# The spreading matmul of the routed MoE stages, with all 128 weight rows instead of 64

## The chip, the cores and the metric

One core of one Trainium2 chip runs the whole program. The metric is the device time of one execution in microseconds, as the median of several runs; lower is better. Beside it stands a profiled execution: one run recorded by the hardware profiler, with every instruction of TensorE (PE; its weight loads are PEld), VectorE (DVE), ScalarE (ACT), GpSimd (POOL) and the DMA queues.

## The reference

The program is a chain of six residual stages on 16 x 256 = 4096 tokens of width 128: an MoE with 8 experts of which each token takes one ("ff0"), softmax attention ("at"), the same MoE again, then a routed MoE ("ff1"), linear attention with a decaying memory ("la"), and the routed MoE again. The change concerns the two "ff1" stages. Each starts with a layer norm and then computes, with 32 real and 8 empty experts of inner width 64, of which a token takes 6:

```python
scores = jax.nn.softmax(x @ classifier_weight.T, axis=-1)
_, topk_idx = jax.lax.top_k(scores + e_score_correction_bias[None, :], K)
topk_w = jnp.take_along_axis(scores, topk_idx, axis=1) * SCALE
w_full = zeros((T, E_T)).at[arange(T)[:, None], topk_idx].add(topk_w)
out0 = x * w_full[:, E_R:].sum(axis=-1, keepdims=True)
# then for each of the 32 experts, with its weight we per token:
gate, up = jnp.split(x @ Wgu.T, 2, axis=-1)
y = jax.nn.silu(gate) * up @ Wd.T
out = out + we[:, None] * y
```

## The kernel before, in words

Every engine has its own program, written out by hand; semaphores order them. Matrices in f32 are split into two f16 halves, a high and a low part, and a product is three matmuls: high by high, high by low, low by high.

In an "ff1" stage every token goes through every expert, and the routing weight, zero for most, is multiplied in. Two experts of inner width 64 lie side by side on 128 partitions, so there are U1 = 16 expert pairs. The 4096 tokens are taken in CHUNKS = 8 chunks of 512. A stage is thus 8 x 16 = 128 steps; the step with chunk c and pair k has the running number u = 16c + k. `f1_chunks` writes the first four and the last four steps of a chunk out and loops over the rest, and gives the same order to TensorE, ScalarE and VectorE.

A step's work, by engine:

- TensorE (`f1_pe`), in step u: wait until VectorE's t2 of unit u is done; then `hidden` of unit u+2, six matmuls (three of wg by tokens into PSUM bank b, three of wu into bank 2+b; lines 860 to 862), with b = u mod 2; then `weights` of unit u+2 (line 866), one matmul of the constant `sel1` by the transposed routing weights `wT` into bank 4+b, which puts each expert's weight on the 64 partitions of that expert; then wait for VectorE's low part of unit u-1, and `down` of unit u-1, three matmuls into the accumulator bank 6 (lines 878 to 880).
- ScalarE (`f1_act`): Silu of the gate (line 932), when `weights` of the unit is done; then the high f16 part of the product of the unit before (line 921).
- VectorE (`f1_dve`): t1 = up x gate (line 970), the low f16 part of the unit before (line 946), t2 = t1 x spread routing weight (line 979).

Once per chunk, in the steps behind its end, ScalarE copies the accumulator to yT (line 925, ahead of the Silu of the next chunk's step 2, once the last down matmul is done), TensorE turns it back by four transposes (line 886), VectorE adds it to X (line 953, in step 12 of the next chunk) and, in the first of the two stages, takes the new row statistics (line 332, step 13) and prepares the next layer norm in steps 1 to 3 of the last chunk (lines 347 to 353).

Ahead of the first step lies the routing. VectorE (`f1_route_dve`) takes the maximum and subtracts it (lines 771, 772), waits for ScalarE's exponential (line 812), normalises (from line 774), finds the top 8 and marks them (784 to 788), and writes `wsplit`: for each of 32 token tiles 32 high parts and 32 low parts in f16 (lines 791, 793). TensorE (`f1_route_pe`) turns each tile of `wsplit` by a matmul with the identity (line 824), and ScalarE copies the result from PSUM to `wT` (line 815), in eight copies of 512 tokens. Meanwhile GpSimd (`f1_pool`) makes two passes over X (line 807) for the empty experts. `sel1` is a 128-row constant of which rows 64 to 127 are zero; rows e and 32+e hold ones for the 64 columns of expert e. Region R is one SBUF buffer that the stages share; `wT` is its last 8 KB.

Of the kernel before, what the change touches and what calls it, by code (L numbers as in the profile page):

```python
# [16 lines left out]
ACT = mybir.ActivationFunctionType  # L17
# [3 lines left out]
F16 = mybir.dt.float16  # L21
I32 = mybir.dt.int32

P = 128
TOKENS = 4096
TILES = TOKENS // P
CHUNK_T = 4
CHUNKS = TILES // CHUNK_T
CW = CHUNK_T * P
# [11 lines left out]
E1R, E1T, TOPK1 = 32, 40, 6  # L41
# [17 lines left out]
def macaron(nc, t, out, stages):  # L59
    with ExitStack() as ctx:  # L60
        def sb(name, shape, dt=F32):
            return ctx.enter_context(nc.sbuf_tensor(name, shape, dt))
# [3 lines left out]
        def S(name):  # L66
            if name not in sems:
                sems[name] = ctx.enter_context(nc.semaphore(name))
            return sems[name]

        PS = ctx.enter_context(nc.psum_tensor("PS", [P, 8, 512], F32))
# [11 lines left out]
        ident16 = sb("ident16", [P, P], F16)  # L83
# [19 lines left out]
        const16 = {n: sb(n, [P, w], F16) for n, w in CONST16.items()}  # L103
# [50 lines left out]
        take = region()  # L154
# [10 lines left out]
        take = region()  # L165
# [19 lines left out]
        take = region()  # L185
        lg, s2, s3 = (take([TILES, E1T]) for _ in range(3))
        top8 = take([TILES, 8])
        wsplit = take([TILES, 2 * E1R], F16)
        r4 = take([4, TILES])

        wT = R[:, (REGION - 2 * TOKENS) // 4:].bitcast(F16)
# [10 lines left out]
        take = region()  # L202
# [15 lines left out]
        take = region()  # L218
# [36 lines left out]
        def loaded(eng, *names):  # L255
            for n in names:
                eng.wait_ge(load_sem(n), 16 * (len(LOAD_GROUPS[group[n]]) if n in group else 1))
# [66 lines left out]
        def link(v, ins):  # L324
            links[0] += 1
            ins.then_inc(S("dve_link"), 1)
            v.wait_ge(S("dve_link"), links[0])
# [45 lines left out]
        def cols(c, w=CW):  # L373
            return bass.ds(c * w, w)
# [390 lines left out]
        def f1_route_dve(v, n):  # L765
            def bc(a):
                return a.unsqueeze(2).broadcast_to([P, TILES, E1T])

            loaded(v, "eb")

            link(v, v.tensor_reduce(r4[:, 0, :], lg, AX.X, ALU.max))
            v.tensor_tensor(lg, lg, bc(r4[:, 0, :]), ALU.subtract).then_inc(S("f1_shift"), 1)
            v.wait_ge(S("f1_exp"), n + 1)
            link(v, v.tensor_reduce(r4[:, 1, :], s2, AX.X, ALU.add))
            link(v, v.reciprocal(r4[:, 2, :], r4[:, 1, :]))

            if n == 0:
                v.tensor_scalar(plain["eb"][:, :], plain["eb"][:, :], H_SCALE, None, ALU.mult)
            link(v, v.tensor_scalar(r4[:, 2, :], r4[:, 2, :], H_SCALE, None, ALU.mult))
            link(v, v.tensor_tensor(s3, s2, bc(r4[:, 2, :]), ALU.mult))  # L780

            link(v, v.tensor_tensor(lg, s3, plain["eb"][:, :].unsqueeze(1).broadcast_to([P, TILES, E1T]), ALU.add))
            for k in range(TILES):
                ins = v.max(top8[:, k, :], lg[:, k, :])
            link(v, ins)
            link(v, v.memset(top8[:, :, TOPK1:8], HUGE))
            for k in range(TILES):
                ins = v.match_replace(s2[:, k, :], top8[:, k, :], lg[:, k, :], TAKEN)
            link(v, ins)
            link(v, v.scalar_tensor_tensor(s2, s2, TAKEN, s3, ALU.is_equal, ALU.mult))  # L790
            v.tensor_copy(wsplit[:, :, 0:E1R], s2[:, :, 0:E1R])
            link(v, v.tensor_reduce(r4[:, 3, :], s2[:, :, E1R:E1T], AX.X, ALU.add))
            v.tensor_tensor(wsplit[:, :, E1R:2 * E1R], s2[:, :, 0:E1R], wsplit[:, :, 0:E1R], ALU.subtract).then_inc(S("f1_w"), 1)

            v.scalar_tensor_tensor(nmr[:, :], mean[:, :], -1.0, rstd[:, :], ALU.mult, ALU.mult)
            link(v, v.tensor_scalar(r4[:, 3, :], r4[:, 3, :], 0.5 * ROUTE_SCALE / (X_SCALE * H_SCALE), None, ALU.mult))
            link(v, v.tensor_tensor(x_mul[:, :], r4[:, 3, :], rstd[:, :], ALU.mult))
            link(v, v.tensor_scalar(x_mul[:, :], x_mul[:, :], 1.0, None, ALU.add))
            v.tensor_tensor(x_add[:, :], r4[:, 3, :], nmr[:, :], ALU.mult).then_inc(S("f1_xm"), 1)
# [10 lines left out]
        def f1_route_act(act, n):  # L810
            act.wait_ge(S("f1_shift"), n + 1)
            act.activation(s2, lg, ACT.Exp, scale=INV_A).then_inc(S("f1_exp"), 1)
            for c in range(CHUNKS):
                act.wait_ge(S("f1_wT_ps"), c + 1 + n * CHUNKS)
                act.activation(wT[0:2 * E1R, c * CW:(c + 1) * CW], PS[0:2 * E1R, 4 + c % 4, :], ACT.Copy).then_inc(S("f1_wT"), 1)  # L815

        def f1_route_pe(pe, n):

            pe.wait_ge(S("f1_w"), n + 1)
            for c in range(CHUNKS):  # L820
                if c >= 4:
                    pe.wait_ge(S("f1_wT"), c - 3 + n * CHUNKS)
                for k in range(CHUNK_T):
                    ins = pe.matmul(PS[0:2 * E1R, 4 + c % 4, k * P:(k + 1) * P], wsplit[:, c * CHUNK_T + k, :], ident16[:, :],
                                    start=True, stop=True)
                ins.then_inc(S("f1_wT_ps"), 1)
            pe.wait_ge(S("f1_wT"), (n + 1) * CHUNKS)
# [24 lines left out]
        def f1_pe(pe, n, q):  # L852
            split_ready(pe, "wg", "wu", "wd")
            loaded(pe, "sel1")

            def hidden(c, k, b):

                w, tok = bass.ds(k * P, P), cols(c)
                for nm, bank in (("wg", b), ("wu", 2 + b)):
                    pe.matmul(PS[:, bank, :], hi[nm][:, w], XH[:, tok], start=True, stop=False)  # L860
                    pe.matmul(PS[:, bank, :], hi[nm][:, w], XL[:, tok], start=False, stop=False)  # L861
                    pe.matmul(PS[:, bank, :], lo[nm][:, w], XH[:, tok], start=False, stop=True)  # L862

            def weights(c, k, b):

                pe.matmul(PS[:, 4 + b, :], const16["sel1"][0:2 * E1R, bass.ds(k * P, P)], wT[0:2 * E1R, cols(c)], start=True,  # L866
                          stop=True).then_inc(S("f1_up"), 1)

            def up(c, k, b):

                pe.wait_ge(S("f1_t2"), (c + n * CHUNKS) * U1 + k - 1)
                hidden(c, k, b)
                weights(c, k, b)

            def down(c, k, j, start, stop):
                pe.wait_ge(S("f1_lo"), (c + n * CHUNKS) * U1 + k + 1)
                w = bass.ds(k * P, P)
                pe.matmul(PS[:, ACC, :], hi["wd"][:, w], h_hi[:, j, :], start=start, stop=False)  # L878
                pe.matmul(PS[:, ACC, :], hi["wd"][:, w], h_lo[:, j, :], start=False, stop=False)  # L879
                pe.matmul(PS[:, ACC, :], lo["wd"][:, w], h_hi[:, j, :], start=False, stop=stop).then_inc(S("f1_down"), 1)  # L880

            def by_token(c):

                pe.wait_ge(S("f1_yT"), c + n * CHUNKS + 1)
                for k in range(CHUNK_T):
                    ins = pe.transpose(PS[:, MISC, k * P:(k + 1) * P], yT[:, k * P:(k + 1) * P], ident[:, :])
                ins.then_inc(S("f1_y"), 1)

            def step(c, k, j, first, last):
                at = k if isinstance(k, int) else None  # L890
                if at == 0 and first:
                    for b in range(2):
                        weights(c, b, b)
                if at is None or at < U1 - 2:
                    up(c, k + 2, j % 2)
                elif not last:
                    up(c + 1, at + 2 - U1, j % 2)
                if at != 0:
                    if at == 1 and not first:

                        pe.wait_ge(S("f1_yT"), c + n * CHUNKS)
                    down(c, k - 1, (j - 1) % H_BUF, at == 1, False)
                elif not first:
                    down(c - 1, U1 - 1, H_BUF - 1, False, True)
                if at == 2 and not first:
                    by_token(c - 1)
                if at == U1 - 1 and last:
                    down(c, at, j, False, True)
                    by_token(c)


            pe.wait_ge(S("p1_lg"), (q + 1) * CHUNKS)
            for b in range(2):
                hidden(0, b, b)
            f1_route_pe(pe, n)
            f1_chunks(pe, step)

# [899 lines left out]
```

## Time and profile before

| | us |
|---|---|
| median of 3 runs | 1643.41 |
| lowest and highest | 1641.12, 1643.7 |
| span of the profiled execution, first to last instruction | 1640.2 |
| busy in the span: PE | 1256.3 (77%) |
| DVE | 1116.3 (68%) |
| PEld | 678.8 |
| ACT | 625.5 (38%) |
| POOL | 375.0 (23%) |

The profile states no time of its own for the profiled execution beside its span; the median of the runs is 3.2 us above that span. The steps of the first "ff1" stage begin at 865.8 us of the span and those of the second end it. Busy time of PE counts modelled ends of matmuls that overlap, so the start-to-start distance of matmuls tells more than their duration. An idle time in brackets is that of the engine just before the instruction, with what ended it; "issue" means nothing that the profile shows.

### The profile page before, as it was taken

The page shows a single profiled execution, that of the slowest core. Times are in us where ns is not written, and L with a number is a line of the kernel's source. Part 1 is how long each engine was busy: PE and PEld are TensorE (multiplying, and loading weights), DVE is VectorE, ACT ScalarE, POOL GpSimd, SP SyncE. Part 2 cuts the span into 40 slices and gives each one's busy share as a digit, 9 for nine tenths or more (in the row PEclk, how much of TensorE's full clock was granted, in tenths as well). Part 3 has the DMA queues.
Part 4 walks back from the last instruction along what each step waited for, and adds up shares of the span by engine and source line. Part 5 has one row for each costly group of instructions (what it writes and reads, how often), then busy time and mean ns, then how long its engine had stood idle before and what let it go on. Part 6 is the DMA issues. An engine that isn't in the chain of part 4 may idle for free.

```text
span 1640.2 us, 29091 instructions
## 1 busy us (share of the span) xinstructions
PE 1256.3 (77%) x9220; PEld 678.8 (41%) x9221; DVE 1116.3 (68%) x2455; ACT 625.5 (38%) x1045; POOL 375.0 (23%) x478
## 2 busy tenths in 40 slices
PE   3038947999999750589237999999987489999998
PEld 2026733555666430466123333333366323333333
DVE  6614437888888662344477788887878777777776
ACT  2213322555555420233014444444422244444444
POOL 5643352333333347233503000000101020000000
PEclk9999976999999855799557999999989589999999
DMA  9362020000000002300200000000000000000000
GB/s 210 115 133 46 24 71 1 2 0 0 0 0 0 2 0 92 84 23 24 65 1 0 1 0 0 0 0 0 1 0 1 0 1 7 6 7 6 6 6 13
DMA packets 47399, 38.87 MB, mean 24 GB/s; under 512 B 5471, under 2 KB 44129, under 8 KB 46701
## 3 DMA queue, kind: packets, MB, share of 16 engines
q1 hardware_dynamic: 42732, 28.62, 7.3%
q0 software_dynamic: 4608, 9.48, 1.7%
q8 instruction: 36, 0.59, 0.2%
q14 instruction: 23, 0.18, 0.0%
HBM read 21.24 MB, written 16.85 MB: 23 GB/s over the span
## 4 chain that ended last, share of the span: by engine, by line
PE 53%; issue 18%; POOL 12%; DVE 12%; ACT 3%; DMA 2%; POOLq 0%; DVEq 0%; SPq 0%; ACTq 0%
PE PS L860 6%; PE PS L862 6%; PE PS L861 6%; PE PS L878 5%; PE PS L866 5%; POOL sorted_x L533 5%; POOL R L1421 5%; PE PS L880 3%; PE PS L879 3%; PE PS L638 2%; PE PS L626 2%; PE PS L622 2%; DVE xn L366 1%; POOL carrier L1418 1%; DVE stats L332 1%
## 5 line engine op out<-in xcount | busy, mean ns | idle before, releaser
L970 DVE SCALAR_TENSOR_TENSOR R<-PS,R 128x512 f32<-128x512 f32 x256 | 176.7, 690 | 138.0 <-ACT R L932 138.0
L932 ACT ACTIVATE R<-PS 128x512 f32<-128x512 f32 x256 | 152.5, 597 | 292.0 <-PE PS L866 291.9
L946 DVE TENSOR_TENSOR R<-R 128x512 f16<-128x512 f32 x256 | 187.0, 731 | 3.1 <-ACT R L921 1.4
L979 DVE TENSOR_TENSOR R<-R,PS 128x512 f32<-128x512 f32 x256 | 174.1, 680 | 0.1
L921 ACT ACTIVATE R<-R 128x512 f16<-128x512 f32 x256 | 159.5, 623 | 25.2 <-DVE R L979 25.2
L358 POOL TENSOR_TENSOR rstd<-ve,minus_half 128x8 f32<-128x8 f32 x24 | 39.7, 1660 | 420.8 <-DVE ve L353 420.8
L1239 ACT ACTIVATE R<-PS 128x768 f32<-128x768 f32 x128 | 103.5, 809 | 52.5 <-PE PS L1122 50.6
L860 PE MATMUL PS<-XH,wg_hi 128*128 (+1 forms) x256 | 99.0, 387 | 26.1 <-DVE R L979 25.1
L555 POOL DMA_INDIRECT tokens_y<-R,target x80 | 81.8, 1022 | 140.8 <-ACT R L708 121.8
L611 PE MATMUL PS<-ident,R 128*128 128x128 f16 x80 | 16.8, 245 | 122.4 <-DMA R<-sorted_x 119.4
L737 DVE CAST R<-R 128x512 f16<-128x512 f32 x80 | 34.7, 434 | 109.2 <-PE PS L640 102.0
L878 PE MATMUL PS<-R,wd_hi 128*128 128x512 f16 x256 | 99.9, 390 | 3.6 <-DVE R L946 3.6
L866 PE MATMUL PS<-R,sel 64*128 (+1 forms) x256 | 99.8, 391 | 2.2 <-ACT R L815 2.2
L861 PE MATMUL PS<-XL,wg_hi 128*128 (+1 forms) x256 | 99.1, 387 | 0.0
L862 PE MATMUL PS<-XH,wg_lo 128*128 (+1 forms) x256 | 99.1, 387 | 0.0
L860 PE MATMUL PS<-XH,wu_hi 128*128 (+1 forms) x256 | 99.1, 387 | 0.0
L861 PE MATMUL PS<-XL,wu_hi 128*128 (+1 forms) x256 | 99.0, 387 | 0.0
L862 PE MATMUL PS<-XH,wu_lo 128*128 (+1 forms) x256 | 98.8, 386 | 0.0
L879 PE MATMUL PS<-R,wd_hi 128*128 128x512 f16 x256 | 97.4, 380 | 0.0
L880 PE MATMUL PS<-R,wd_lo 128*128 128x512 f16 x256 | 97.4, 380 | 0.0
L701 ACT ACTIVATE R<-PS 128x512 f32<-128x512 f32 x80 | 47.8, 597 | 126.0 <-PE PS L628 82.5
L391 PE MATMUL PS<-ident,xn 128*128 128x128 f32 x128 | 34.9, 432 | 70.9 <-DVE xn L366 69.0
(278 smaller groups left out, 3057.2 us busy)
## 6 DMA issues: line engine op xcount, KB each, us to landing
sorted_x<-zeros SPq DMA_DIRECT2D x20, 258.0 KB, 10.1
R<-sorted_x SPq DMA_DIRECT2D x10, 516.0 KB, 6.5
R<-in_w SPq DMA_DIRECT2D x2, 2048.0 KB, 9.2
R<-tokens_y SPq DMA_DIRECT2D x8, 512.0 KB, 6.1
X<-in_x SPq DMA_DIRECT2D x4, 512.0 KB, 5.0
out<-X SPq DMA_DIRECT2D x8, 256.0 KB, 2.3
tokens_y<-R,target POOLq DMA_INDIRECT x80, 2.2
sorted_x<-R,pos POOLq DMA_INDIRECT x64, 2.5
```

The costliest lines, as they stand in the source:

```text
L860: pe.matmul(PS[:, bank, :], hi[nm][:, w], XH[:, tok], start=True, stop=False)
L861: pe.matmul(PS[:, bank, :], hi[nm][:, w], XL[:, tok], start=False, stop=False)
L862: pe.matmul(PS[:, bank, :], lo[nm][:, w], XH[:, tok], start=False, stop=True)
L866: pe.matmul(PS[:, 4 + b, :], const16["sel1"][0:2 * E1R, bass.ds(k * P, P)], wT[0:2 * E1R, cols(c)], start=True, stop=True).then_inc(S("f1_ ...
L878: pe.matmul(PS[:, ACC, :], hi["wd"][:, w], h_hi[:, j, :], start=start, stop=False)
L879: pe.matmul(PS[:, ACC, :], hi["wd"][:, w], h_lo[:, j, :], start=False, stop=False)
L880: pe.matmul(PS[:, ACC, :], lo["wd"][:, w], h_hi[:, j, :], start=False, stop=stop).then_inc(S("f1_down"), 1)
L921: act.activation(h_hi[:, j, :], t2[:, j % 2, :], ACT.Copy).then_inc(S("f1_hi"), 1)
L932: act.activation(gate[:, j % 2, :], PS[:, j % 2, :], ACT.Silu, scale=INV_A).then_inc(S("f1_act"), 1)
L946: v.tensor_tensor(h_lo[:, j, :], t2[:, j % 2, :], h_hi[:, j, :], ALU.subtract).then_inc(S("f1_lo"), 1)
L970: v.scalar_tensor_tensor(t1[:, b, :], PS[:, 2 + b, :], INV_A, gate[:, b, :], ALU.mult, ALU.mult).then_inc(S("f1_t1"), 1)
L979: v.tensor_tensor(t2[:, b, :], t1[:, b, :], PS[:, 4 + b, :], ALU.mult).then_inc(S("f1_t2"), 1)
```

## The change

`wsplit` gets 128 columns per token tile instead of 64, and VectorE sets the new 64 to zero, behind the subtraction of the maximum and ahead of its wait for the exponential. The transposes of line 824 now give 128 rows, of which 64 are zero; the copies of line 815 take all 128 partitions; and the spreading matmul multiplies all 128 rows of `sel1` by all 128 rows of `wT`. The result is the same sum.

```diff
@@ -185,7 +185,7 @@
         take = region()
         lg, s2, s3 = (take([TILES, E1T]) for _ in range(3))
         top8 = take([TILES, 8])
-        wsplit = take([TILES, 2 * E1R], F16)
+        wsplit = take([TILES, P], F16)
         r4 = take([4, TILES])
 
         wT = R[:, (REGION - 2 * TOKENS) // 4:].bitcast(F16)
@@ -770,6 +770,8 @@
 
             link(v, v.tensor_reduce(r4[:, 0, :], lg, AX.X, ALU.max))
             v.tensor_tensor(lg, lg, bc(r4[:, 0, :]), ALU.subtract).then_inc(S("f1_shift"), 1)
+
+            v.memset(wsplit[:, :, 2 * E1R:P], 0.0)
             v.wait_ge(S("f1_exp"), n + 1)
             link(v, v.tensor_reduce(r4[:, 1, :], s2, AX.X, ALU.add))
             link(v, v.reciprocal(r4[:, 2, :], r4[:, 1, :]))
@@ -812,7 +814,7 @@
             act.activation(s2, lg, ACT.Exp, scale=INV_A).then_inc(S("f1_exp"), 1)
             for c in range(CHUNKS):
                 act.wait_ge(S("f1_wT_ps"), c + 1 + n * CHUNKS)
-                act.activation(wT[0:2 * E1R, c * CW:(c + 1) * CW], PS[0:2 * E1R, 4 + c % 4, :], ACT.Copy).then_inc(S("f1_wT"), 1)
+                act.activation(wT[:, c * CW:(c + 1) * CW], PS[:, 4 + c % 4, :], ACT.Copy).then_inc(S("f1_wT"), 1)
 
         def f1_route_pe(pe, n):
 
@@ -821,7 +823,7 @@
                 if c >= 4:
                     pe.wait_ge(S("f1_wT"), c - 3 + n * CHUNKS)
                 for k in range(CHUNK_T):
-                    ins = pe.matmul(PS[0:2 * E1R, 4 + c % 4, k * P:(k + 1) * P], wsplit[:, c * CHUNK_T + k, :], ident16[:, :],
+                    ins = pe.matmul(PS[:, 4 + c % 4, k * P:(k + 1) * P], wsplit[:, c * CHUNK_T + k, :], ident16[:, :],
                                     start=True, stop=True)
                 ins.then_inc(S("f1_wT_ps"), 1)
             pe.wait_ge(S("f1_wT"), (n + 1) * CHUNKS)
@@ -863,7 +865,7 @@
 
             def weights(c, k, b):
 
-                pe.matmul(PS[:, 4 + b, :], const16["sel1"][0:2 * E1R, bass.ds(k * P, P)], wT[0:2 * E1R, cols(c)], start=True,
+                pe.matmul(PS[:, 4 + b, :], const16["sel1"][:, bass.ds(k * P, P)], wT[:, cols(c)], start=True,
                           stop=True).then_inc(S("f1_up"), 1)
 
             def up(c, k, b):
```

## Rows read from the trace of the kernel before

**Rows 1.** The chain that ended last, from 1450 to 1466 us, by line.

```profile
by line: PE PS L860 18.9%; PE PS L861 18.9%; PE PS L862 18.9%; PE PS L878 14.1%; PE PS L866 11.9%; PE PS L879 9.4%; PE PS L880 9.4%
```

**Rows 2.** Windows: span; busy us and counts of PE, PEld, DVE, ACT, POOL; clock; DMA; GB/s.

```profile
860.00:880.00 20.00, 10.60 (x47) 5.07 (x47) 13.16 (x14) 8.20 (x14) 14.07 (x2) 0.50 0.00 0
...
1100.00:1120.00 20.00, 19.27 (x85) 7.50 (x84) 16.45 (x30) 9.52 (x17) 0.00 (x0) 1.00 0.00 0
...
1140.00:1160.00 20.00, 19.28 (x84) 7.30 (x83) 18.37 (x50) 9.36 (x18) 4.92 (x3) 1.00 0.00 0
```

**Rows 3.** Timeline of one step: start us, duration us, engine, line, operation [idle before].

```profile
952.64 0.39 PE L866 MATMUL PS<-R,sel 64*128 x1
952.96 0.10 PEld L878 LDWEIGHTS PS<-R,wd_hi 128*128 128x128 f16 x1 [0.23 <-issue]
...
953.07 0.60 ACT L932 ACTIVATE R<-PS 128x512 f32<-128x512 f32 x1 [1.25 <-PE PS L866]
953.19 0.38 PE L879 MATMUL PS<-R,wd_hi 128*128 128x512 f16 x1
...
953.40 0.10 PEld L860 LDWEIGHTS PS<-XH,wg_hi 128*128 128x128 f16 x1
...
953.70 0.69 DVE L970 SCALAR_TENSOR_TENSOR R<-PS,R 128x512 f32<-128x512 f32 x1 [0.48 <-ACT R L932]
...
954.70 0.38 PE L862 MATMUL PS<-XH,wu_lo 128*128 x1
954.90 0.68 DVE L979 TENSOR_TENSOR R<-R,PS 128x512 f32<-128x512 f32 x1
...
955.01 0.39 PE L866 MATMUL PS<-R,sel 64*128 x1
```

**Rows 4.** All instances of L866: what its weight loads waited for, us and times.

```profile
  issue: 108.4, 252
```

**Rows 5.** Timeline of weight loads in the attention stage.

```profile
400.30 0.09 PEld L1120 LDWEIGHTS PS<-R 32*128 32x128 f16 x2 [0.20 <-issue]
```

**Rows 6.** Timeline at a chunk boundary of the first L1 MoE stage.

```profile
955.77 0.38 PE L880 MATMUL PS<-R,wd_lo 128*128 128x512 f16 x1
...
955.99 0.38 PE L860 MATMUL PS<-XH,wg_hi 128*128 x1
...
956.19 0.60 ACT L925 ACTIVATE R<-PS 128x512 f32<-128x512 f32 x1 [2.00 <-PE PS L880]
...
958.51 0.68 DVE L979 TENSOR_TENSOR R<-R,PS 128x512 f32<-128x512 f32 x1
...
959.25 0.39 PE L860 MATMUL PS<-XH,wg_hi 128*128 x1 [0.73 <-DVE R L979]
...
959.47 0.38 PE L861 MATMUL PS<-XL,wg_hi 128*128 x1
...
960.65 0.39 PE L866 MATMUL PS<-R,sel 64*128 x1
```

**Rows 7.** Timeline of VectorE late in a chunk of that stage.

```profile
946.06 0.86 DVE L332 BATCH_NORM_STATS2 stats<-X  x4
946.85 0.67 DVE L970 SCALAR_TENSOR_TENSOR R<-PS,R 128x512 f32<-128x512 f32 x1
```

**Rows 8.** Timeline at that stage's start: routing transposes, first late step; ScalarE's copies.

```profile
861.10 3.62 PE L824 MATMUL PS<-ident,R 128*64 128x128 f16 x32 [17.48 <-DVE R L793]
...
877.33 0.61 PE L860 MATMUL PS<-XH,wg_hi 128*128 128x512 f16 x1 [4.90 <-DVE R L979]
...
861.77 3.97 ACT L815 ACTIVATE R<-PS 64x512 f16<-64x512 f32 x8 [18.93 <-PE PS L824]
```

**Rows 9.** Timeline of VectorE in the routing: the wait for the exponential, a small memset.

```profile
842.87 1.49 DVE L774 TENSOR_REDUCE R<-R 128x32 f32<-128x1280 f32 x1 [1.33 <-ACT R L812]
...
851.56 0.11 DVE L786 MEMSET R<- 128x64 f32 x1
```

**Rows 10.** Groups by line and form: a memset (busy us, mean ns, idle before).

```profile
L483 DVE MEMSET R<- 128x256 f32 x2 | 0.5, 272 | 0.0
```

## The prediction

> **What bounds the kernel now.** I read the chain that ended last first. Inside a routed stage it stays on TensorE: the shares of [rows 1] are all matmuls of L860 to L880, in a stretch of some seven steps, and no other engine appears in it. Next come the windows: in 20 us of the first L1 MoE stage TensorE is busy for 19.27 us, VectorE for 16.45, ScalarE for 9.52, and the granted clock is 1.00, the 2.4 GHz level [rows 2]. TensorE sets the pace there, with VectorE not far behind. Then I read the timeline of one step. A step (one expert pair of one chunk) is ten matmuls: three for the gate, three for the up projection, the spreading matmul of L866, three down matmuls. From L866 to the next L866 it takes 955.01 - 952.64 = 2.37 us [rows 3]. The seven intervals inside it, from L879 to the last L862, take 954.70 - 953.19 = 1.51 us, so a matmul costs 0.2157 us when nothing disturbs it [rows 3]; ten would be 2.157 us. The missing 0.21 us lies on both sides of L866: 0.31 us from L862 to L866 and 0.32 us from L866 to L878 [rows 3]. The weight loads say why. The load of L860 starts at 953.40, with the L880 matmul still to stream, and costs nothing; that of L878 starts only at 952.96, after an idle of 0.23 us that ended with "issue", no semaphore [rows 3]. The same holds for L866's own load: 252 of its 256 instances waited 108.4 us in all, 0.43 us each, again for nothing but issue [rows 4]. The loads run ahead among matmuls of the same 128 rows and stop running ahead where the number of rows changes from 128 to 64 and back. The attention stage shows it for another size: the load of the 32-row L1120 after matmuls of 128 rows idles 0.20 us for issue [rows 5].
>
> **The change, part by part.** *L866 with 128 rows.* Both changes of row count go. If the loads of L866 and L878 then run ahead as L860's does, a step costs TensorE ten undisturbed matmuls, 2.157 us: a gain of 0.21 us. The first three steps of each stage don't get it, since TensorE waits there for VectorE (4.90 us at 877.33 [rows 8]), itself held up by GpSimd's passes over X. That leaves 125 steps in each of two stages: 250 x 0.21 = 52.5 us. From below the price is bounded by nothing (the load keeps waiting), from above by the 0.21 us, since the nine others in the step have no gap of their own.
>
> A rule speaks against this step. The load of L860 overlaps the running L880, both of 128 rows, at no cost [rows 3]. In "TensorE: Matmul & The Clock Gate", section "Part 3: Packing small matmuls", the Trainium skill says that weight loads overlap with running matmuls only when their row groups differ. The row does not agree; by the rule the loads around L866 would still wait and the sum would lose its 52.5 us, which is rival 2.
>
> *What comes late next.* Units u and u+2 are tied: the gate matmuls of u+2 overwrite PSUM that t2 of unit u must have read, so L860 waits for L979. From L866 at 952.64 the path runs over ScalarE (953.07), VectorE (953.70 to the last at 954.90, plus 0.68) to 955.58: 2.94 us [rows 3]. From the end of L979 to a waiting L860 it is 959.25 - (958.51 + 0.68) = 0.06 us [rows 6]. So L860 of u+2 can start 3.00 us after L866 of u. Now it starts after 955.99 - 952.64 = 3.35 us [rows 3, 6]: spare 0.35. With 14 undisturbed intervals it would start at 3.02 us: spare 0.02. The ring over two units costs 3.00 + 1.31 = 4.31 us (the second part is L860 to L866, 0.22 + 5 x 0.2157), TensorE alone 4.31 us. They tie. TensorE still sets the steady step, but each delay on VectorE or ScalarE, which 0.35 us swallowed before, is now paid. Three such delays:
>
> - Chunk boundary, 7 per stage. ScalarE's L925 waits for the last down matmul and holds back the next Silu. From L866 at 955.01 to L860 at 959.25 it is 4.24 us [rows 3, 6]; only the piece up to L880 (0.76 us) shrinks, to 0.65. Two steps now take 960.65 - 955.01 = 5.64 us; they will take 4.13 + 1.31 = 5.44, a gain of 0.20 where 0.42 was booked. Loss 0.22 x 14 = 3.1 us.
> - The add L953 (a VectorE instruction of this size holds it for 0.60 us, half of the 1.20 from L970 to L979 [rows 3]) and, in the first stage alone, the statistics L332 (946.85 - 946.06 = 0.79 us) [rows 7]. VectorE's three instructions of a step need some 1.81 us at this rate (the first one 0.61); a step leaves it 2.157 - 1.81 = 0.35 us free. The add makes it 0.25 late, the statistics in the next step 0.25 + 0.79 - 0.35 = 0.69. Loss 7 x 0.69 + 7 x 0.25 = 6.6 us.
> - The layer norm's preparation in three steps of the last chunk of the first stage. VectorE is busy for 18.37 us there against 16.45 [rows 2], some 2 us more, mostly behind the L925 delay. Loss 0 to 0.6, taken 0.3 us.
>
> Last, when the ring binds and L860's load is exposed, L860 to L861 takes 959.47 - 959.25 = 0.22 us, not 0.2157 [rows 6]. At 0.01 us in every second step that is 1.2 us. The bounds of this unknown: nothing (TensorE leads), or a whole load of 0.10 us [rows 3] exposed every second step, 12 us.
>
> *The transposes of L824 and the copies of L815.* L824 writes 128 PSUM rows instead of 64, L815 copies 128 partitions instead of 64. 32 transposes take 3.62 us and 8 copies 3.97 us, the copies ending last [rows 8]. A copy of 128x512 by L932 takes 0.60 us [rows 3], and eight of 64 rows pipeline at 0.50: no dearer by the row count. The 64-column weight load becomes one of 128 columns; four transposes take 0.45 us, hidden under a copy of 0.50 us. Cost between 0 and 0.5 us per stage, taken 0. Without that cover each transpose's extra load would be at most 0.10 us, 3.2 us per stage.
>
> *The memset.* 2,048 f16 elements per partition on VectorE, ahead of the wait for the exponential. VectorE idles 1.33 us there now [rows 9]. A memset of 64 elements took 0.11 us and one of 256 took 0.272 [rows 9, 10]: 0.84 ns per element, so 1.78 us, 0.45 more than the gap. That row is of f32; at half the elements it would be 0.9 us and hidden. At most, at 0.272 per 256, it is 2.2 us. Cost 0 to 0.9, taken 0.45 us per stage, 0.9 us in all; TensorE waits for this route, so it counts. The Trainium skill ("VectorE: DVE Perf Modes", section "Zero memsets can be issued as uint32 (trn2)") states one cycle per element whatever the type, and half the elements where a zero is issued in 4-byte words; by the second form the memset would hide and 0.9 us come back, and no run here shows yet which form this is.
>
> *The sum.* 52.5 - 3.1 - 6.6 - 0.3 - 1.2 - 0.9 = 40.4 us. The profiled execution spans 1640.2 us, which becomes 1599.8. The runs have a median of 1643.41 and a lowest of 1641.12, 3.2 and 0.9 us above that span. Against the median: 1603 us. Nothing is added or removed outside the two stages.
>
> **The rivals.**
>
> 1. *The ring or VectorE binds.* The cadence holds only where results arrive early. With L860's load exposed every second step, 12 us of gain go: 1603 - 1.2 + 12 = 1614 us. VectorE's row of 1.81 per step lies against it, the spare of 0.02 us for it.
> 2. *The load of L866 still does not run ahead.* Then the reason is not the row count, and L866 and L878 keep their 0.1 us each: 1643.41 + 0.9 = 1644 us. Against it is that nine of ten matmuls of 128 rows show no such gap, and [rows 5].
> 3. *The clock falls: slower.* Twice the rows in one matmul of ten, and no pauses around it. If the chip granted half the clock (1.2 GHz, as in the idle-ridden start of the stage, where [rows 2] has 0.50), ten matmuls would cost 4.31 us, 2.15 more than at full clock. It decides from 40.4 / 2.15 = 19 steps on; in one in four of 250 steps it gives 1603 + 63 x 2.15 = 1738 us. Against it: nine full-row matmuls in a row already run at a granted clock of 1.00.
> 4. *The late work hides better than I count.* If VectorE catches up without TensorE waiting, 6.6 + 1.2 us come back: 1595 us.
>
> **How the numbers follow.** The forecast and its near neighbourhood 0.65, rival 1 0.20, rival 4 0.10, rival 2 0.03, rival 3 0.02. The likeliest case alone spans 1598 to 1609 us. The range takes in rival 1 with two microseconds for a run's scatter, and part of rival 4: 1597 to 1616. A change of under 0.2% (3.3 us) can't be told from none here; only rival 2 lies there, rival 3 beyond it. Faster 0.95, same 0.03, slower 0.02.
>
> **What would show it.** After: L866's load starts with the L862 matmul ahead of it and has no issue idle; the ten starts are evenly 0.216 apart; a step takes 2.16 to 2.17 us; VectorE's idle ahead of L970 falls from 0.48 to some 0.27. TensorE's waits for L979 rise: longer at each boundary (about 1.1 us instead of 0.73) and new ones of 0.25 and 0.4 us after L953 and L332. A memset of about 1.8 us stands ahead of L774. I am wrong if the gaps around L866 stay (rival 2), or if steady steps take 2.20 us or more with L860 waiting for L979 in every second one (rival 1).

## The result, and the profile after

The changed kernel takes 1603.57 us, median of 4 runs (1600.69 to 1604.33), against 1643.56 us for the kernel before on the same chip (1641.12 to 1644.19). The ratio is 0.9751, with a 95% interval of 0.9737 to 0.9766: 40 us faster. The profiled execution spans 1602.6 us, against 1640.2.

The lines of the changed kernel stand two lower from the memset on: L860 to L862 become L862 to L864, L866 becomes L868, L878 to L880 become L880 to L882, L932 becomes L934, L970 and L979 become L972 and L981.

Two looped steps of the first L1 MoE stage, timeline of the changed kernel, to be read against [rows 3] (start us, duration us, engine, line, operation, idle before):

```profile
936.61 0.10 PEld L868 LDWEIGHTS PS<-R,sel 128*128 x1
936.82 0.38 PE L868 MATMUL PS<-R,sel 128*128 x1
936.82 0.10 PEld L880 LDWEIGHTS PS<-R,wd_hi 128*128 x1
936.85 0.68 DVE L981 TENSOR_TENSOR R<-R,PS 128x512 f32<-128x512 f32 x1
...
937.24 0.60 ACT L934 ACTIVATE R<-PS 128x512 f32<-128x512 f32 x1 [1.10 <-PE PS L868]
...
937.67 0.10 PEld L862 LDWEIGHTS PS<-XH,wg_hi 128*128 x1 [0.32 <-issue]
937.68 0.38 PE L862 MATMUL PS<-XH,wg_hi 128*128 x1
...
937.87 0.69 DVE L972 SCALAR_TENSOR_TENSOR R<-PS,R 128x512 f32<-128x512 f32 x1 [0.33 <-ACT R L934]
...
938.98 0.38 PE L868 MATMUL PS<-R,sel 128*128 x1
...
939.07 0.68 DVE L981 TENSOR_TENSOR R<-R,PS 128x512 f32<-128x512 f32 x1
...
939.89 0.10 PEld L862 LDWEIGHTS PS<-XH,wg_hi 128*128 x1 [0.38 <-issue]
...
939.89 0.39 PE L862 MATMUL PS<-XH,wg_hi 128*128 x1
...
941.20 0.38 PE L868 MATMUL PS<-R,sel 128*128 x1
```

L868's load starts at 936.61, a hundredth of a microsecond behind the start of the L864 matmul ahead of it (936.60), and the load of L880 starts with L868 itself. Neither has an idle. The total over all 256 instances says the same; it was 108.4 us in [rows 4]:

```profile
  issue: 1.1, 4
```

From L868 to L868 it is 938.98 - 936.82 = 2.16 us, and then 941.20 - 938.98 = 2.22 us, where [rows 3] has 2.37. So steps alternate. The longer one is not TensorE's own: L981 ends at 939.07 + 0.68 = 939.75, and the gate matmul's load follows at 939.89. In every second step TensorE now waits for t2 of the unit two back: this is the sign that the prediction gave for its rival 1.

The window of the changed kernel that answers to the middle one of [rows 2] shows where VectorE and the clock stand:

```profile
1100.00:1120.00 20.00, 19.06 (x90) 8.38 (x89) 16.10 (x27) 9.61 (x18) 0.00 (x0) 1.00 0.00 0
```

More matmuls fall into 20 us (90 for 85), and the granted clock is 1.00 as before. VectorE's 16.10 us against 16.45 are other pieces of a chunk (27 instructions for 30); over the 160 us from 1000 to 1160 its busy time rises from 130.1 to 137.9 us.

A chunk boundary of the changed kernel, against [rows 6]:

```profile
1063.83 0.38 PE L868 MATMUL PS<-R,sel 128*128 x1
...
1064.47 0.38 PE L882 MATMUL PS<-R,wd_lo 128*128 128x512 f16 x1
...
1064.89 0.60 ACT L927 ACTIVATE R<-PS 128x512 f32<-128x512 f32 x1 [1.75 <-PE PS L882]
...
1065.38 0.59 ACT L934 ACTIVATE R<-PS 128x512 f32<-128x512 f32 x1
...
1067.21 0.68 DVE L981 TENSOR_TENSOR R<-R,PS 128x512 f32<-128x512 f32 x1
...
1067.95 0.39 PE L862 MATMUL PS<-XH,wg_hi 128*128 x1 [0.94 <-DVE R L981]
```

From L868 at 1063.83 to L862 at 1067.95 it is 4.12 us, as against 4.24: the idle ahead of L862 is now 0.94 us instead of 0.73, since nothing shortened the way over L927.

The add and the statistics in the changed kernel:

```profile
941.83 0.68 DVE L955 SCALAR_TENSOR_TENSOR X<-PS,X 128x512 f32 x1
...
944.22 0.87 DVE L332 BATCH_NORM_STATS2 stats<-X  x4
...
945.67 0.38 PE L868 MATMUL PS<-R,sel 128*128 x1
...
946.19 0.68 DVE L981 TENSOR_TENSOR R<-R,PS 128x512 f32<-128x512 f32 x1
...
947.02 0.39 PE L862 MATMUL PS<-XH,wg_hi 128*128 x1 [0.32 <-DVE R L981]
...
948.32 0.38 PE L868 MATMUL PS<-R,sel 128*128 x1
```

Behind the add L955 and the statistics L332, L981 of the second next unit ends at 946.19 + 0.68 = 946.87, and TensorE stood idle for 0.32 us. The step takes 948.32 - 945.67 = 2.65 us, 0.49 us longer than an undisturbed one; the step ahead of it, behind the add alone, takes 2.31 or 2.32. Before, the same work ([rows 7]) left all steps there at 2.36 or 2.37 us.

The memset in the changed kernel, against [rows 9]:

```profile
844.41 0.91 DVE L774 MEMSET R<- 128x1024 uint32 x1 [0.16 <-issue]
845.58 1.49 DVE L776 TENSOR_REDUCE R<-R 128x32 f32<-128x1280 f32 x1 [0.26 <-ACT R L814]
```

It was issued as 1,024 elements of uint32, took 0.91 us, and L776 still waits 0.26 us for the exponential behind it. The routing takes as long as before: from its first instruction L771 to the first spreading matmul it is 868.53 - 841.23 = 27.30 us, against 865.80 - 838.52 = 27.28.

The starts of all 128 spreading matmuls of a stage can be read off the timelines. From the first to the last:

| us | stage one | stage two | a middle chunk of each |
|---|---|---|---|
| before | 317.37 | 317.78 | 39.21, 39.21 |
| after | 299.48 | 296.28 | 37.04, 36.55 |
| less | 17.89 | 21.50 | 2.17, 2.66 |

Together that is 39.4 us. The span fell by 37.6, so all else in the two profiled executions differs by 1.8 us the other way. The first spreading matmul started at 864.6 to 866.3 us in seven of the eleven profiles of this study and at 867.1 to 868.5 in the four others. All kernels with 64 rows in every step are among the seven, but the ones with 96 rows and with the loop written out and t2 first are too. Between the kernels before and after, the 2.7 us stand already at L771 (838.52 and 841.23), ahead of every instruction that the change touches; where they come from was not followed up.

### The profile page after: what moved, and what is told of

Same layout as the page of the kernel before. It is cut to its first block, busy times and chain, and to the rows that moved or that the text cites. A ratio compares the mean times of both kernels' runs of the same rounds, so it can differ in the third digit from the quotient of the medians.

```text
span 1602.6 us, 29093 instructions
## 1 busy us (share of the span) xinstructions
PE 1212.7 (76%) x9220; PEld 691.0 (43%) x9221; DVE 1116.6 (70%) x2457; ACT 626.4 (39%) x1045; POOL 373.7 (23%) x478
## 4 chain that ended last, share of the span: by engine, by line
PE 48%; issue 20%; DVE 14%; POOL 13%; ACT 3%; DMA 2%; DVEq 1%; POOLq 0%; SPq 0%; ACTq 0%
PE PS L862 6%; PE PS L864 6%; PE PS L863 6%; POOL sorted_x L533 5%; POOL R L1423 5%; PE PS L868 3%; PE PS L880 3%; PE PS L882 3%; PE PS L881 3%; PE PS L638 2%; PE PS L626 2%; PE PS L622 2%; DVE stats L332 2%; DVE R L948 2%; DVE R L981 2%
## 5 line engine op out<-in xcount | busy, mean ns | idle before, releaser
L934 ACT ACTIVATE R<-PS 128x512 f32<-128x512 f32 x256 | 152.6, 597 | 253.1 <-PE PS L868 253.1
L972 DVE SCALAR_TENSOR_TENSOR R<-PS,R 128x512 f32<-128x512 f32 x256 | 176.8, 691 | 98.3 <-ACT R L934 97.7
L948 DVE TENSOR_TENSOR R<-R 128x512 f16<-128x512 f32 x256 | 187.2, 731 | 3.8 <-ACT R L923 1.4
L981 DVE TENSOR_TENSOR R<-R,PS 128x512 f32<-128x512 f32 x256 | 174.5, 682 | 0.1
L862 PE MATMUL PS<-XH,wg_hi 128*128 (+1 forms) x256 | 99.9, 390 | 30.6 <-DVE R L981 29.5
L880 PE MATMUL PS<-R,wd_hi 128*128 128x512 f16 x256 | 97.3, 380 | 4.0 <-DVE R L948 4.0
L868 PE MATMUL PS<-R,sel 128*128 (+1 forms) x256 | 98.6, 387 | 2.3 <-ACT R L817 2.3
L863 PE MATMUL PS<-XL,wg_hi 128*128 (+1 forms) x256 | 99.0, 387 | 0.0
L864 PE MATMUL PS<-XH,wg_lo 128*128 (+1 forms) x256 | 99.0, 387 | 0.0
L862 PE MATMUL PS<-XH,wu_hi 128*128 (+1 forms) x256 | 98.9, 386 | 0.0
L863 PE MATMUL PS<-XL,wu_hi 128*128 (+1 forms) x256 | 98.6, 385 | 0.0
L864 PE MATMUL PS<-XH,wu_lo 128*128 (+1 forms) x256 | 98.5, 385 | 0.0
L882 PE MATMUL PS<-R,wd_lo 128*128 128x512 f16 x256 | 97.1, 379 | 0.0
```

Of the source, the lines that this page charges most:

```text
L868: pe.matmul(PS[:, 4 + b, :], const16["sel1"][:, bass.ds(k * P, P)], wT[:, cols(c)], start=True, stop=True).then_inc(S("f1_up"), 1)
L934: act.activation(gate[:, j % 2, :], PS[:, j % 2, :], ACT.Silu, scale=INV_A).then_inc(S("f1_act"), 1)
L948: v.tensor_tensor(h_lo[:, j, :], t2[:, j % 2, :], h_hi[:, j, :], ALU.subtract).then_inc(S("f1_lo"), 1)
L972: v.scalar_tensor_tensor(t1[:, b, :], PS[:, 2 + b, :], INV_A, gate[:, b, :], ALU.mult, ALU.mult).then_inc(S("f1_t1"), 1)
L981: v.tensor_tensor(t2[:, b, :], t1[:, b, :], PS[:, 4 + b, :], ALU.mult).then_inc(S("f1_t2"), 1)
```

## The experiments

Each kernel is timed against the kernel before on its own chip; ratios are to that. Four kernels shared one chip (before: 1641.71 us): the padding alone, 96 rows, the loop written out, and t2 ahead of the low part. Four shared another (1643.32): every second unit, t2 first on the kernel before, t2 first with the loop written out, and the late copy. The last had a third (1643.13).

**The padding without the full rows.** The changed kernel, but:

```diff
-pe.matmul(PS[:, 4 + b, :], const16["sel1"][:, bass.ds(k * P, P)], wT[:, cols(c)], ...
+pe.matmul(PS[:, 4 + b, :], const16["sel1"][0:2 * E1R, bass.ds(k * P, P)], wT[0:2 * E1R, cols(c)], ...
```

> The changed kernel with its memset, its transposes to 128 rows and its copies of 128 partitions, but the spreading matmul reads 64 rows again. My theory (the whole gain is the row count of this one matmul, through the two weight loads around it): back to the time before, 1641 to 1646 us, steps of 2.37 us, issue idle of about 0.42 us ahead of the matmul's load and 0.23 us ahead of the next. Rival (part of the gain is in the routing, which the pad makes cheaper or dearer): over 2 us away from the kernel before.

Measured 1642.18 us, ratio 1.0 (0.9986 to 1.0014). All instances of the matmul, load durations in ns and idle of the load in us and times:

```profile
L868 PEld LDWEIGHTS PS<-R,sel x256: 91/92/114, 864.6 to 1628.7; 64*128 64x128 f16 x64, 64*128 x64
...
  issue: 108.4, 252
```

The idle is that of [rows 4] to the tenth. The memset, the wider transposes and the wider copies cost nothing that can be measured, and bring nothing; the whole gain belongs to the row count of one matmul.

**96 rows.** The same place with `[0:96, ...]` for both operands.

> The changed kernel, but the spreading matmul reads rows 0 to 95 of 128 (rows 64 to 95 are zero, so the sum is the same). Theory A (loads stop running ahead at any change of the number of rows): the gaps around the matmul are back, 1641 to 1646 us. Theory B (only a matmul that fits in a half or a quarter of the rows makes the array switch; 96 rows take the whole array): steps as in the changed kernel, 1601 to 1606 us. I lean to B, 0.6 to 0.4.

Measured 1603.45 us, ratio 0.9756 (0.9735 to 0.9778), the time of the changed kernel.

```profile
L868 PEld LDWEIGHTS PS<-R,sel x256: 96/98/152, 866.1 to 1590.0; 96*128 96x128 f16 x64, 96*128 x64
...
  issue: 1.1, 4
```

So "the same number of rows" was too narrow a reading of mine. 96 rows among 128 cause no idle, 64 do, and so do the 32 of [rows 5]. What the chip seems to tell apart is whether the matmul fits a half or a quarter of the rows. That agrees with the Trainium skill (TensorEngine Tiling (Array Packing), "Available Configurations" and "Key Properties"), which lists 32, 64 and 128 rows as row configurations and says that a change between them drains the engine. Where between 64 and 128 the limit lies is not shown, as 96 is the only such count that was run.

**Every second unit with 64 rows.**

```diff
+rr = P if b else 2 * E1R
-pe.matmul(PS[:, 4 + b, :], const16["sel1"][:, ...], wT[:, cols(c)], ...
+pe.matmul(PS[:, 4 + b, :], const16["sel1"][0:rr, ...], wT[0:rr, cols(c)], ...
```

> The changed kernel, but the spreading matmul reads 128 rows only for units with odd number and 64 rows for even ones. Theory (each switch of the array costs TensorE 0.1 us, and the ring has spare again as the longer steps give it room): two steps take 4.31 + 0.21 = 4.52 us, no step of 2.22; 21 to 24 us below before, 1618 to 1621 us. Rival (the gain needs all switches gone, as a run of undisturbed loads): below 10 us of gain, over 1632 us.

Measured 1621.24 us, ratio 0.9871 (0.9849 to 0.9892), 0.24 us above the theory's window of 1618 to 1621 and far from the rival's 1632 and more. Weight loads in two neighbouring steps:

```profile
931.39 0.10 PEld L869 LDWEIGHTS PS<-R,sel 128*128 x1
...
933.33 0.10 PEld L864 LDWEIGHTS PS<-XH,wu_lo 128*128 x1
933.85 0.09 PEld L869 LDWEIGHTS PS<-R,sel 64*128 x1 [0.42 <-issue]
934.17 0.10 PEld L881 LDWEIGHTS PS<-R,wd_hi 128*128 x1 [0.23 <-issue]
```

The full-row load at 931.39 has no idle, the 64-row one at 933.85 has its 0.42 us, and the load behind it 0.23. Looped steps take 2.27 and 2.25 us in turn, 4.52 for two, as the theory had it: the cost is paid at each visit of a 64-row matmul, and half the visits gone bring 22 us of 40. It is more than a half because the ring has spare in these longer steps: two of them are 0.22 us shorter than before (4.52 for 4.74), and two of the changed kernel, where the ring binds, only 0.36 (4.38).

**The loop written out.** In the changed kernel:

```diff
-                for k in range(H_BUF):
-                    step(k, k)
-                with eng.Fori(1, U1 // H_BUF - 1) as q:
-                    for j in range(H_BUF):
-                        step(q * H_BUF + j, j)
-                for k in range(U1 - H_BUF, U1):
+                for k in range(U1):
                     step(k, k % H_BUF)
```

> The changed kernel, with the 16 steps of a chunk written out on TensorE, ScalarE and VectorE instead of the eight middle ones in a loop. In the changed kernel every second step in the loop takes 2.22 us instead of 2.16, and the load of the gate matmul starts 0.14 us after the end of t2 there against 0.06 us in the steps written out. Theory (register instructions for the addresses of a looped step stand behind the wait and make the ring between TensorE and VectorE 0.08 us longer): all steady steps at 2.16 us, some 70 long steps lose 0.065 us each, 4 to 5 us less than the changed kernel, 1597 to 1601 us. Rival (the 0.14 us is the semaphore's own latency or a clash on PSUM): the 2.22 us stay, 1602 to 1606 us.

Measured 1600.30 us, ratio 0.9734 (0.9713 to 0.9755). Against the changed kernel's ratio of 0.9751 the intervals overlap, so the times alone do not settle it; the traces do. Two neighbouring steps (L863 is the spreading matmul here, L857 the gate's, L976 t2):

```profile
932.79 0.38 PE L863 MATMUL PS<-R,sel 128*128 x1
...
932.88 0.68 DVE L976 TENSOR_TENSOR R<-R,PS 128x512 f32<-128x512 f32 x1
...
933.62 0.10 PEld L857 LDWEIGHTS PS<-XH,wg_hi 128*128 128x128 f16 x1 [0.30 <-DVE R L976]
933.65 0.38 PE L857 MATMUL PS<-XH,wg_hi 128*128 x1
...
934.95 0.38 PE L863 MATMUL PS<-R,sel 128*128 x1
```

L976 ends at 932.88 + 0.68 = 933.56 and the load follows 0.06 us later, at 933.62, where the changed kernel took 0.14. A step is 934.95 - 932.79 = 2.16 us, and every step that was looped is 2.15 or 2.16 now. From the first spreading matmul to the last, the stages take 297.92 and 295.06 us, 1.56 and 1.22 less than the changed kernel: 2.8 us. The instructions of the gate and up lines in a stretch of 270 us say what went: first the changed kernel, then this one (register instructions on TensorE's queue, ns each; then what the loads waited for, us and times).

```profile
L862 PEldq FUSED_REGOPS  x74: 46/46/60, 890.2 to 1159.9; - x74
L862 PEldq ALU_OP  x61: 32/32/32, 890.5 to 1158.0; - x61
...
  issue: 26.4, 67
  DVE R L981: 26.0, 46
```

```profile
L857 PEldq FUSED_REGOPS  x12: 46/46/46, 912.6 to 1129.3; - x12
...
  DVE R L976: 43.0, 101
  issue: 7.1, 12
```

A looped step computes its addresses on TensorE's queue. Around the gate matmul's load at 937.67 the FUSED_REGOPS of 46 ns stands at 937.6, between the end of t2 (937.53) and the load, and the ALU_OP of 32 ns at 937.8, behind the load; so the first is in the way and the second is not. It makes up 0.046 of the 0.08 us, and the rest went with it. With the loop written out they are nearly gone, and the loads wait for VectorE directly instead of for "issue". The 12 that are left stand two to a chunk, and one of the two stands in the step of 2.22 us that stays, in step 1 of a chunk: there the load still follows t2 by 0.13 us (1338.97 to 1339.10 in the second stage), though that step was never in the inner loop. The step behind the add, where TensorE waits for VectorE anyway, now costs 0.22 us instead of 0.16. So my figure of 4 to 5 us was too high.

**t2 ahead of the low part.** VectorE's order in a step of the changed kernel is turned:

```diff
-                if at != 0:
-                    low(c, k - 1, (j - 1) % H_BUF)
-                elif not first:
-                    low(c - 1, U1 - 1, H_BUF - 1)
                 v.wait_ge(S("f1_t1"), u + 1)
...
                 v.tensor_tensor(t2[:, b, :], ...).then_inc(S("f1_t2"), 1)
+                if at != 0:
+                    low(c, k - 1, (j - 1) % H_BUF)
+                elif not first:
+                    low(c - 1, U1 - 1, H_BUF - 1)
```

> The changed kernel with VectorE's order turned: t1 of unit u, t2 of unit u, and only then the low part of unit u-1. The ring from the spreading matmul over Silu, t1 and t2 back to the gate matmul of unit u+2 gets some 0.5 us shorter, at about 0.1 us more VectorE time per step. Theory (since the change the ring has no spare and every delay on VectorE or ScalarE is paid): steady steps 2.16 us throughout, two steps at a chunk boundary 5.0 us instead of 5.43, 1588 to 1593 us. Rival (TensorE alone or VectorE's throughput sets the step now): 1601 to 1607 us.

Measured 1584.97 us, ratio 0.9641 (0.9621 to 0.9661): faster than the theory's window. VectorE in one step (L972 t1, L977 t2, L948 low part):

```profile
929.81 0.69 DVE L972 SCALAR_TENSOR_TENSOR R<-PS,R 128x512 f32<-128x512 f32 x1
930.62 0.69 DVE L977 TENSOR_TENSOR R<-R,PS 128x512 f32<-128x512 f32 x1
931.23 0.68 DVE L948 TENSOR_TENSOR R<-R 128x512 f16<-128x512 f32 x1
...
931.79 0.38 PE L862 MATMUL PS<-XH,wg_hi 128*128 x1
...
931.97 0.69 DVE L972 SCALAR_TENSOR_TENSOR R<-PS,R 128x512 f32<-128x512 f32 x1
```

t2 starts 0.81 us behind t1, against 0.60 + 0.60 us when the low part stood between (937.87 to 939.07 in the changed kernel). From t1 to t1 VectorE takes 2.16 us with no idle shown, and TensorE has 2.16 us in every looped step: t2 ends at 930.62 + 0.69 = 931.31, 0.48 us ahead of the gate matmul that waits for it (931.79), where the way from one to the other takes 0.06 to 0.14. The middle chunk takes 36.18 us in stage one and 35.61 in stage two, against 37.04 and 36.55. What I had left out is the start of a stage. There a low part lasts 6.85 us beside GpSimd's pass (6.31 in this kernel), and t2 now goes ahead of it: the third step falls from 8.14 to 2.58 us, the fourth, which waits for that low part, rises from 2.53 to 6.29, and the first chunk takes 40.72 us instead of 42.74. Not everything got better: the step behind the statistics takes 2.73 us instead of 2.65.

**The same turn on the kernel before.**

> The kernel before (64 rows) with VectorE's order turned as in the run with t2 first: t1, t2, then the low part. On the changed kernel this turn was worth some 18 us. Theory (with 64 rows the ring has 0.35 us to spare, so the turn pays only at chunk boundaries, 14 x 0.46 us, and in the first steps of each stage, about 2 us each): steady steps stay at 2.37 us, 8 to 11 us below before, 1631 to 1635 us. Rival (the turn is worth as much with 64 rows, so the ring had nothing to do with the change): 1622 to 1626 us.

Measured 1630.29 us, ratio 0.9928 (0.9906 to 0.995): 13 us, more than the theory's 8 to 11, less than the rival's 17 and more. The looped steps are 2.36 and 2.37 us, untouched. Boundaries give 39.21 - 38.73 = 0.48 us each, 6.7 in all, and the first chunks 1.93 and 2.05; by the stages' lengths the sum is 10.6 us (635.15 - 624.53), and the rest lies within the runs' scatter. On the changed kernel the same comparison is 595.76 - 579.69 = 16.1 us. The difference of 5.5 us is mainly what the ring's long steps and the wait behind the add cost only since the step is short; the wait behind the statistics is no part of it, as it stays with t2 first.

**Both, with the loop written out.**

> The changed kernel with t2 first and with all 16 steps of a chunk written out. Writing them out was worth 3 us where the ring bound. Theory (with t2 first the ring has spare, the register instructions behind the wait are hidden): same as with t2 first alone, 1583 to 1587 us. Rival (register instructions cost TensorE time in any case): 3 us less, 1580 to 1583 us.

Measured 1586.38 us, ratio 0.9655 (0.9637 to 0.9672): the same as with t2 first alone. Once the ring has spare, the register instructions are hidden.

**Silu ahead of the accumulator's copy.** The kernel with t2 first, and in ScalarE's step:

```diff
-                if at == 2 and not first:
-                    sums(c - 1)
                 act.wait_ge(S("f1_up"), (c + n * CHUNKS) * U1 + k + 1)
                 act.activation(gate[:, j % 2, :], ..., ACT.Silu, scale=INV_A).then_inc(S("f1_act"), 1)
+                if at == 2 and not first:
+                    sums(c - 1)
```

> The changed kernel with t2 first, and in step 2 of a chunk ScalarE runs the Silu ahead of the copy of the accumulator (which waits for the last down matmul of the chunk before), not behind it. Theory (at a chunk boundary the Silu is late only because of that copy, and TensorE then waits 0.64 us): the step of 2.80 us becomes 2.16, 14 x 0.64 = 9 us less than with t2 first, 1574 to 1578 us. Rival (TensorE then waits for the copy itself ahead of its next down matmul, or the late high part holds VectorE): 1581 to 1586 us.

Measured 1577.68 us (1575.39 to 1579.17), ratio 0.9596 (0.9577 to 0.9615). A chunk boundary of this kernel (L932 is the Silu, L927 the copy):

```profile
913.05 0.38 PE L868 MATMUL PS<-R,sel 128*128 x1
...
913.47 0.60 ACT L932 ACTIVATE R<-PS 128x512 f32<-128x512 f32 x1 [1.04 <-PE PS L868]
...
913.70 0.38 PE L882 MATMUL PS<-R,wd_lo 128*128 128x512 f16 x1
...
914.12 0.60 ACT L927 ACTIVATE R<-PS 128x512 f32<-128x512 f32 x1
...
915.21 0.38 PE L868 MATMUL PS<-R,sel 128*128 x1
```

The Silu starts 0.42 us after L868 and the copy waits behind it for L882. The step is 915.21 - 913.05 = 2.16 us where it was 2.80, and where the changed kernel had 3.27. In the second stage each of the 16 steps of a chunk is now 2.16 us but the one with the four transposes, 2.60: 34.97 us per chunk, and a window there is full:

```profile
1500.00:1520.00 20.00, 20.00 (x97) 9.32 (x95) 17.87 (x28) 10.64 (x19) 0.00 (x0) 1.00 0.00 0
```

This version beats both kernels: 66 us less than before, 26 less than the changed one.

**The kernel before with both turns.** The last two edits on the kernel with 64 rows.

> The kernel before (64 rows) with both turns of order: t2 first on VectorE, Silu ahead of the accumulator's copy on ScalarE. Against the same order with 128 rows (1577.7 us) it measures the row count where almost nothing else is late. Theory: 250 steps x 0.21 us = 52.5, less 7 x 0.57 us for the add and the statistics, which only the shorter step lays bare, and about 1.5 us in the first and last chunks: 47 us between the two, this one at 1623 to 1627 us. Rival (the row count is worth about the same 40 us whatever the order, as it was before): 1616 to 1620 us.

Measured 1622.40 us, ratio 0.9875 (0.9858 to 0.9891). That is 0.6 us below the theory's window of 1623 to 1627 and 2.4 above the rival's of 1616 to 1620, and the medians, from two chips, lie 44.7 us apart: between the theory's 47 and the rival's 40, nearer to the theory. The profiles tell the two apart better. The two stages take 309.27 + 309.21 = 618.48 us here and 288.07 + 283.64 = 571.71 with full rows: 46.8 us. So the same change of row count is worth 39.4 us inside the stages in the old order and 46.8 where less is late behind it.

## Why the prediction was right, and where its terms were off

The forecast was 1603 us and the time 1603.57. The main mechanism held, the two loads around L866. The reading that TensorE would still set the steady step did not, and terms missed both ways; that the time came within 1 us is in part luck.

- *Two switches per step, 0.21 us.* Held: 2.37 to 2.16 us in undisturbed steps, no idle left at the two loads, nothing gained by the padding alone. The reason given, "the number of rows changes", was too narrow a reading: 96 rows cost nothing.
- *The rule against it.* By the Trainium skill ("TensorE: Matmul & The Clock Gate", "Part 3: Packing small matmuls") loads overlap only across different row groups. No trace here agrees: the load of L868, in the same rows as its forerunner, starts at 936.61 while L864 streams.
- *The ring, 1.2 us.* This is the term that was mis-sized. I took the way from the end of t2 to the waiting matmul, 0.06 us, from a step written out and used it for looped ones, where it is 0.14. With 0.08 us more, two steps take 4.38 us instead of 4.31. Four or five steps per chunk lose 0.065 us: a middle chunk of stage one should take 16 x 2.157 for the matmuls, 0.44 for the transposes, 1.11 at the boundary and 0.65 for add and statistics, 36.71, and takes 37.04. The 0.33 us, in 16 chunks, make about 5 us. The prediction's own sign for rival 1, steady steps of 2.20 us or more with the gate matmul waiting for t2 in every second one, came true with 2.22; rival 1's price of 12 us did not. Writing the loop out took 2.8 us of it away.
- *Chunk boundary, 3.1 us.* Two steps take 2.16 + 3.27 = 5.43 us where 5.44 was forecast and 5.64 stood before. Held. The idle of about 1.1 us named as its sign is what the step loses against 2.16; the idle that the profile shows is 0.94.
- *Add and statistics, 6.6 us.* The steps behind them are longer by 0.16 and 0.49 us, where I had 0.25 and 0.44. The 0.16 comes seven times per stage, the 0.49 six times in the first, as the seventh statistics lie behind the last spreading matmul: 14 x 0.16 + 6 x 0.49 = 5.2 us.
- *Layer norm's preparation, 0.3 us.* In the last chunk of stage one three steps of 2.70, 2.73 and 2.72 us stand where stage two has 2.16, 3.27 and 2.59: 0.13 us.
- *The memset, 0.9 us.* Missed: it costs nothing. I priced 2,048 elements from a memset of f32 values; it went out as 1,024 words, 0.91 us, and fits the idle of 1.33. That is the form the Trainium skill describes ("VectorE: DVE Perf Modes", "Zero memsets can be issued as uint32 (trn2)"), and its count of elements agrees with the trace.
- *Transposes and copies, nothing.* Held: 32 transposes in 3.60 us against 3.62, 8 copies in 4.03 against 3.97.
- *The rest.* The sum of the terms for the stages was 41.3 us and the stages gave 39.4. The ring took 4 us more; the boundaries, the add, the statistics and the last chunk gave 1.7 back, and the first chunk of stage two gave 0.4 us more than counted, as its fourth step took 2.40 us against 3.06. Missing the memset offset 0.9, and the scatter between runs is as large as what is left.

Rivals 2, 3 and 4 are out: the idle at the load is gone, the granted clock is 1.00 in the window shown, and TensorE does wait behind the add.

## What to carry to other kernels

Look at the weight loads, not only at the matmuls: a load that idles for "issue" next to a matmul of half the rows is paid twice per visit, and filling the rows with zeros removes both at no cost where the operands can be padded off the path. Before booking such a gain, work out the way round the other engines for one unit and compare it with the new step; here it had 0.35 us of spare, and the change used it up. Putting the instruction that closes the ring first gave another 18 us; within the stages it is 16.1 us, of which 10.6 came on the kernel before as well and 5.5 only since the spare was gone. Take a latency from the same kind of code as the one it is used for, looped or written out.

## What the runs showed of the hardware that was not expected

A register instruction of 46 ns between a wait on TensorE's queue and the weight load behind it makes the way from the end of t2 to that load 0.14 us instead of 0.06, and it is visible only where that way sets the pace (2.8 us of the changed kernel, nothing with t2 first). A matmul of 96 rows between ones of 128 runs as one of 128 does (1603.45 us against 1603.57), so it is not the unequal count that costs. A zero memset of f16 over 2,048 elements was carried out as 1,024 words in 0.91 us.
